# An eight-layer vision tower in float32: the dummy matmuls inside its nine norms are taken out

## The chip, the cores and the metric

The kernel runs as one program on the eight NeuronCores of one Trainium2 chip. The metric is the time of one execution in microseconds on the slowest of the eight cores; lower is better.

## The reference

Four images of 5 x 128 x 128 are cut into 256 patches each and projected to 256 features, a class token is put in front (257 tokens), and eight layers follow, each behind a layer norm and added to its input:

```python
h = _L0_tok_ref(x, L0_tok_W, L0_tok_gamma)           # patches @ W, normed, times gamma
h = jnp.concatenate([cls_tok (broadcast), h], axis=1)
h = h + _L0_attn_ref(_layernorm(h), ...)   # retention with decays, 16 heads, gate
h = h + _L0_ffn_ref(_layernorm(h), ...)    # shared expert and 8 experts, top 2
h = h + _L1_attn_ref(_layernorm(h), ...)   # rms norm, causal attention
h = h + _L1_ffn_ref(_layernorm(h), ...)    # 16 experts, top 4, gated
h = h + _L2_attn_ref(_layernorm(h), ...)   # attention, 16 heads of 16
h = h + _L2_ffn_ref(_layernorm(h), ...)    # 32 + 8 experts, top 6, gated
h = h + _L3_attn_ref(_layernorm(h), ...)   # selective state-space scan
h = h + _L3_ffn_ref(_layernorm(h), ...)    # 8 experts, top 1

def _layernorm(x, axis=-1, eps=1e-05):
    m = jnp.mean(x, axis=axis, keepdims=True)
    v = jnp.var(x, axis=axis, keepdims=True)
    return (x - m) / jnp.sqrt(v + eps)
```

The change touches the norms alone.

## The kernel before

Two cores share one image. Each core holds the state of its image in SBUF as `HT`, with features on the partitions (two blocks of 128, `C = 2`) and the 257 tokens, padded to 258, along the free dimension. All cores run the same program on their own data and do not wait for one another. In the last two stages a core finishes only 130 tokens of its own (`HO`, `OWN = 130`).

The work of every engine is written out by hand, stage after stage. For TensorE the order is: token projection (`tok_pe`), the tokens' norm (`tok_norm`), `a0_pe` (with norm `n0`), `f0`, `a1_pe` (`n1`), `f1`, `a2_pe` (`n2`), `f2`, `a3_pe` (`n3`), `f3`; each `f` stage has its own norm. These are the nine norms. An engine works through its list strictly in that order and waits on semaphores. Weights come through a ring of eight SBUF buffers that SyncE's queue fills ahead.

A norm is a relay between three engines, and nothing of another stage runs on TensorE meanwhile. TensorE multiplies the source with a matrix that gives the mean in every row (`ln_mean`, L209); VectorE subtracts it into `XC` (L243); ScalarE squares that into `SQ` (L222); TensorE multiplies the squares with the same matrix (L215, the variance); ScalarE makes the reciprocal root by Ln (L226) and Exp (L229); VectorE multiplies (L235 or L237) into `XN` or, in the stages that split float32 into a high and a low part, first into `xs` high; then TensorE starts on the stage's matmuls (L274 and L275 in most stages, L1801 behind `n3`, L741 in `f3`). The 258 tokens go in two halves of 129 columns, so L209 and L215 are four matmuls each; the last norm has one part of 130 columns, and two.

`keep_clock(pe, n)` (L182) issues `n` matmuls of 128 x 128 on the identity matrix, without a wait ahead of them, into a PSUM bank that is not in use; nobody reads their results. In the norm two stand behind the mean and six behind the variance. Others stand elsewhere: nine ahead of the token projection, three in `a0_pe` right behind `n0`, four to eleven at the ends of the stages, some between heads of the attentions, and four ahead of the last output matmuls of `a3`. In the profile all have line L186. Each float32 matmul of the program gives two MATMUL records (and two weight loads, PEld), so that two dummies are 4 records and six are 12.

Of the kernel before, what the change touches and what calls it, by code (L numbers as in the profile page):

```python
# [95 lines left out]
def build(nc, dram, out):  # L96
# [7 lines left out]
    with ctx:  # L104
# [5 lines left out]
        def sem(name):  # L110
            if name not in sems:
                assert len(sems) < 157, sorted(sems)
                sems[name] = ctx.enter_context(nc.semaphore(name))
            return sems[name]
# [67 lines left out]
        def keep_clock(pe, n, x=ident, bank=7):  # L182


            for _ in range(n):
                pe.matmul(ps[:, bank, 0:P], x, x, start=True, stop=True)  # L186

        class Norm:
# [16 lines left out]
            def pe(self, pe):  # L205
                pe.wait_ge(*self.ready)
                for i, c in self.parts:
                    for k in range(C):
                        mm = pe.matmul(ps[:, i, 0:c.stop - c.start], mean_mat, self.src[:, k, c], start=(k == 0), stop=(k == C - 1))  # L209
                    mm.then_inc(sem("ln_mean"), 1)  # L210
                keep_clock(pe, 2)
                for i, c in self.parts:
                    pe.wait_ge(sem("ln_sq"), self.n + i)
                    for k in range(C):
                        mm = pe.matmul(ps[:, 2 + i, 0:c.stop - c.start], mean_mat, SQ[:, k, c], start=(k == 0), stop=(k == C - 1))  # L215
                    mm.then_inc(sem("ln_var"), 1)
                keep_clock(pe, 6)

            def act(self, act):
                for i, c in self.parts:  # L220
# [43 lines left out]
        def split3(pe, out, w, x, first, last):  # L264

            for n, (i, j) in enumerate(((0, 0), (0, 1), (1, 0))):
                mm = pe.matmul(out, w[i], x[j], start=(first and n == 0), stop=(last and n == 2))  # L267
            return mm

        def staged3(pe, jobs, low_ready):  # L270

            for out, pairs in jobs:
                for k, (w, x) in enumerate(pairs):
                    pe.matmul(out, w[0], x[0], start=(k == 0), stop=False)  # L274
                    pe.matmul(out, w[1], x[0], start=False, stop=False)  # L275
            low_ready()
            for out, pairs in jobs:
                for k, (w, x) in enumerate(pairs):
                    mm = pe.matmul(out, w[0], x[1], start=False, stop=(k == len(pairs) - 1))
            return mm  # L280
# [1994 lines left out]
```

## Time and profile before

| | |
|---|---|
| time before, median of three runs | 681.77 us (680.79 to 688.35) |
| the profiled execution's own time | 680.51 us |
| span of its slowest core (core 6) | 679.0 us |
| spans of the eight cores | 669.6 to 679.0 us |
| mean granted TensorE clock of the cores | 0.969 to 0.982 |
| TensorE matmul busy, core 6 | 615.2 us, 91% of the span |
| VectorE, ScalarE, GpSimdE busy | 425.9, 322.7, 140.5 us |

The span runs from a core's first to its last instruction; some 1.5 us lie around it. The granted clock is the share of TensorE's full clock that the chip let through: 1.00 is 2.4 GHz and 0.50 is 1.2 GHz. A PE record's own length includes the time in TensorE's pipeline, so that one record of 128 columns reads 0.28 us while the next one starts 0.12 us later; steps between starts, not lengths, say how fast the engine works.

### The profile page before, as it was taken

To read this page: it belongs to the slowest core of one execution; us is meant where nothing else is said; L and a number is where in the kernel's file an instruction comes from. 1 tells how busy PE (TensorE), PEld (TensorE's weight loads), DVE (VectorE), ACT (ScalarE), POOL (GpSimd) and SP (SyncE) were. 2 spreads that over 40 slices of the span, in tenths; PEclk is the share of its full clock that TensorE was granted. 3 is DMA by queue.
4 is the path that set the end of the run, shared out by engine and by line. 5 is a ranking of instruction groups with operands and counts; after the bars stand their busy time and mean duration, and the time that the engine had idled before them with its cause. 6 is when DMAs were issued, how large, how long until landed. Compare 5 with 4: busy or idle time off the path is not lost.

```text
span 679.0 us, 15988 instructions; the slowest of 8 cores (669.6 to 679.0 us)
## 1 busy us (share of the span) xinstructions
PE 615.2 (91%) x5333; PEld 570.2 (84%) x5333; DVE 425.9 (63%) x1024; ACT 322.7 (48%) x806; POOL 140.5 (21%) x166
## 2 busy tenths in 40 slices
PE   6899998699999999897899999997798899989997
PEld 5799888699999989786898866787798788878997
DVE  1677757667787467675996267565798547981101
ACT  2823226354364156454655256454465477633341
POOL 0122110002534000001731000000753036660100
PEclk8999899988999999999899999998699999999999
DMA  8613342653333035436214440116743310105930
GB/s 242 228 65 128 127 153 94 251 193 125 135 103 105 3 125 187 173 146 210 99 56 175 155 141 1 63 64 174 273 160 125 125 63 1 64 0 167 281 145 9
DMA packets 14285, 87.17 MB, mean 128 GB/s; under 512 B 1596, under 2 KB 2046, under 8 KB 6142
## 3 DMA queue, kind: packets, MB, share of 16 engines
q1 hardware_dynamic: 12656, 77.90, 33.1%
q10 hardware_dynamic: 1550, 8.26, 4.0%
q8 instruction: 45, 0.74, 0.4%
q14 instruction: 34, 0.28, 0.1%
HBM read 85.95 MB, written 0.20 MB: 127 GB/s over the span
## 4 chain that ended last, share of the span: by engine, by line
PE 68%; DVE 10%; issue 9%; ACT 7%; DMA 5%; ACTq 1%; POOL 0%; DVEq 0%; SPq 0%; POOLq 0%
PE ps L267 29%; PE ps L741 4%; PE ps L1148 4%; PE ps L186 4%; PE ps L400 2%; PE ps L1859 2%; DMA f_rows<-cwt 2%; DVE hb L2006 1%; DMA vecs<-in_vecs 1%; PE ps L439 1%; PE ps L1515 1%; PE ps L1493 1%; PE ps L215 1%; PE ps L1326 1%; PE ps L1302 1%
## 5 line engine op out<-in xcount | busy, mean ns | idle before, releaser
L186 PE MATMUL ps<-consts 128*128 128x128 f32 x382 | 54.4, 283 | 1.7 <-DVE HT L1429 1.6
L186 PEld LDWEIGHTS ps<-consts 128*128 128x128 f32 x382 | 47.9, 194 | 8.8 <-issue 8.5
L1255 POOL TENSOR_TENSOR HT<-HT,f0scaled 128x516 f32<-128x516 f32 x8 | 27.0, 3373 | 106.0 <-DVE f0scaled L1209 105.8
L2006 DVE TENSOR_TENSOR_SCAN hb<-dA,h,ps 128x256 f32<-128x256 f32 x64 | 42.4, 723 | 6.9 <-PE ps L1869 5.0
L1171 ACT ACTIVATE f0raw<-ps 128x516 f32<-128x516 f32 x36 | 21.9, 608 | 51.8 <-PE ps L267 44.9
L1072 POOL TENSOR_TENSOR f2prod<-f2prod,f2rowsa 128x258 f32<-128x258 f32 x16 | 13.3, 867 | 115.8 <-DMA f2rowsa<-f_rows 115.8
L1176 ACT ACTIVATE f3hid<-ps,vecs 128x130 f32<-128x130 f32 x64 | 20.1, 365 | 32.9 <-PE ps L741 32.9
L1859 PE MATMUL ps<-dg,dt 128*128 128x256 f32 x128 | 33.5, 384 | 0.9 <-DVE hb L2006 0.9
L1207 DVE SCALAR_TENSOR_TENSOR f3scaled<-ps,vecs,f3rows 128x130 f32<-128x130 f32 x16 | 4.8, 348 | 44.0 <-PE ps L1148 33.1
L1939 ACT ACTIVATE dA<-d,a3c 128x256 f32<-128x256 f32 x64 | 28.3, 500 | 8.1 <-DVE hb L2006 7.5
L1072 POOL TENSOR_TENSOR f1prod<-f1prod,f1rowsa 128x516 f32<-128x516 f32 x8 | 11.5, 1470 | 98.4 <-DMA f1rowsa<-f_rows 98.4
L222 ACT ACTIVATE SQ<-XC 128x258 f32<-128x258 f32 (+1 forms) x17 | 7.0, 418 | 50.1 <-DVE XC L243 49.8
L741 PE MATMUL ps<-XN,ring 128*128 128x130 f32 x256 | 30.0, 275 | 0.3 <-DVE XN L235 0.3
L1148 PE MATMUL ps<-f3hid,ring 128*128 128x130 f32 x256 | 30.0, 274 | 0.0
L741 PEld LDWEIGHTS ps<-XN,ring 128*128 128x128 f32 x256 | 29.2, 190 | 0.5 <-issue 0.5
L1148 PEld LDWEIGHTS ps<-f3hid,ring 128*128 128x128 f32 x256 | 29.3, 190 | 0.0
L267 PE MATMUL ps<-xshi,f0wu0hi 128*128 128x258 f32 x76 | 22.5, 296 | 7.2 <-ACT f0raw L1171 7.2
L267 PE MATMUL ps<-f0hid0hi,f0wd0hi 128*128 128x258 f32 x80 | 23.5, 294 | 2.2 <-DVE f0scaled L1209 2.2
L1010 ACT ACTIVATE f1sig<-ps,vecs 128x258 f32<-128x258 f32 x32 | 15.3, 478 | 21.3 <-PE ps L267 19.1
L1859 PEld LDWEIGHTS ps<-dg,dt 128*128 128x128 f32 x128 | 22.0, 190 | 3.7 <-issue 1.4
L1045 DVE SCALAR_TENSOR_TENSOR f1prod<-ps,vecs,f1sig 128x258 f32<-128x258 f32 x32 | 15.3, 478 | 15.0 <-ACT f1sig L1010 15.0
L1047 DVE TENSOR_TENSOR f2prod<-ps,f2sig 128x258 f32<-128x258 f32 x32 | 13.4, 419 | 16.4 <-ACT f2sig L1010 16.4
(600 smaller groups left out, 2215.6 us busy)
## 6 DMA issues: line engine op xcount, KB each, us to landing
ring<-in_w_f_up SPq DMA_DIRECT2D x33, 1024.0 KB, 5.6
ring<-in_w_f_dn SPq DMA_DIRECT2D x25, 1024.0 KB, 6.7
ring<-in_w_a SPq DMA_DIRECT2D x8, 706.0 KB, 17.2
ring<-in_w_a SPq DMA_DIRECT2D x8, 577.5 KB, 4.5
f2rowsb<-f_rows ACTq DMA_DIRECT2D x1, 2193.0 KB, 20.7
f2rowsa<-f_rows ACTq DMA_DIRECT2D x1, 1806.0 KB, 13.3
ring<-in_w_a SPq DMA_DIRECT2D x4, 384.0 KB, 3.9
f1rowsb<-f_rows ACTq DMA_DIRECT2D x1, 1032.0 KB, 10.5
```

The source lines that it names most:

```text
L186: pe.matmul(ps[:, bank, 0:P], x, x, start=True, stop=True)
L267: mm = pe.matmul(out, w[i], x[j], start=(first and n == 0), stop=(last and n == 2))
L741: mm = pe.matmul(self.bank(u * f.groups + g, i), raw("f3_up", u)[:, col:col + P], XN[:, k, 0:w], start=(k == 0), stop=(k == C - 1))
L1010: act.activation(self.sig[G % 2], self.bank(G, 0), ACT.Silu, bias=bias).then_inc(self.sem("sig"), 1)
L1072: pool.tensor_tensor(q, q, over(cwb, f.groups), ALU.mult).then_inc(self.sem("raws"), 1)
L1148: mm = pe.matmul(out, raw("f3_dn", u)[:, col:col + P], self.hid[u % 2][0][:, m, :], start=first, stop=last)
L1171: act.activation(self.raw[G % 3], self.bank_pair(G), ACT.Silu).then_inc(self.sem("sig"), 1)
L1176: ins = act.activation(self.hid[u % 2][0][:, m, :], self.bank(G, i), ACT.Relu, bias=vec("f3_b1")[:, u * f.mt + m:u * f.mt + m + 1])
L1255: pool.tensor_tensor(self.h[:, :, 0:w], self.h[:, :, 0:w], self.scaled[u % 2], ALU.add).then_inc(self.sem("added"), 1)
L1859: mm = pe.matmul(state_in(q)[:, :, t * P:(t + 1) * P], dt3[ct % 2][:, t, :], dg3[:, t, 2 * j:2 * j + 2, :], start=True, stop=True)
L1939: e = act.activation(dA3[q % DA][:, i, :], d3[:, ct, 1:N], ACT.Exp, scale=a3c[:, col:col + 1])
L2006: ins = dve.tensor_tensor_scan(hb3[q % HB][:, i, :], dA3[q % DA][:, i, :], state_in(q)[:, i, :], h03[:, ct, n:n + 1], ALU.mult, ALU.add)
```

## The change

Both calls of `keep_clock` in `Norm.pe` are removed. In nine norms that is 72 matmuls, 144 of the MATMUL records. Nothing else differs: the other dummies, the three in `a0_pe` behind `n0` among them, stay, and no wait, buffer or order of another engine is touched.

```diff
--- before.py
+++ after.py
@@ -208,13 +208,11 @@
                     for k in range(C):
                         mm = pe.matmul(ps[:, i, 0:c.stop - c.start], mean_mat, self.src[:, k, c], start=(k == 0), stop=(k == C - 1))
                     mm.then_inc(sem("ln_mean"), 1)
-                keep_clock(pe, 2)
                 for i, c in self.parts:
                     pe.wait_ge(sem("ln_sq"), self.n + i)
                     for k in range(C):
                         mm = pe.matmul(ps[:, 2 + i, 0:c.stop - c.start], mean_mat, SQ[:, k, c], start=(k == 0), stop=(k == C - 1))
                     mm.then_inc(sem("ln_var"), 1)
-                keep_clock(pe, 6)
 
             def act(self, act):
                 for i, c in self.parts:
```

## Rows read from the trace of the kernel before

**Rows 1.** The page: the span, and the group of the dummy matmuls.

```profile
span 679.0 us, 15988 instructions; the slowest of 8 cores (669.6 to 679.0 us)
...
L186 PE MATMUL ps<-consts 128*128 128x128 f32 x382 | 54.4, 283 | 1.7 <-DVE HT L1429 1.6
```

**Rows 2.** Spans of cores 5 and 6, and their mean granted TensorE clock.

```profile
core 5: 669.6 us, clock 0.982
core 6: 679.0 us, clock 0.969
```

**Rows 3.** Timeline, PE: norm ahead of `f1` (start, length, records, idle before it).

```profile
285.28 1.13 PE L209 MATMUL ps<-HT,consts 128*128 128x129 f32 x8 [1.01 <-DVE HT L1429]
286.25 0.61 PE L186 MATMUL ps<-consts 128*128 128x128 f32 x4
287.16 1.13 PE L215 MATMUL ps<-SQ,consts 128*128 128x129 f32 x8 [0.30 <-ACT SQ L222]
288.12 1.50 PE L186 MATMUL ps<-consts 128*128 128x128 f32 x12
290.16 0.36 PE L274 MATMUL ps<-xshi,f1wu0hi 128*128 128x258 f32 x1 [0.54 <-DVE xshi L235]
```

**Rows 4.** Timeline, PE: norm `n3` and the first matmuls behind it.

```profile
538.01 1.13 PE L215 MATMUL ps<-SQ,consts 128*128 128x129 f32 x8 [0.30 <-ACT SQ L222]
538.98 1.50 PE L186 MATMUL ps<-consts 128*128 128x128 f32 x12
542.24 3.71 PE L1801 MATMUL ps<-XN,ring 128*128 128x257 f32 x16 [1.76 <-DVE XN L1973]
```

**Rows 5.** Timeline, PE: the last norm, ahead of `f3`.

```profile
612.63 0.61 PE L186 MATMUL ps<-consts 128*128 128x128 f32 x4
613.99 0.68 PE L215 MATMUL ps<-SQ,consts 128*128 128x130 f32 x4 [0.75 <-ACT SQ L222]
614.51 1.50 PE L186 MATMUL ps<-consts 128*128 128x128 f32 x12
616.33 1.13 PE L741 MATMUL ps<-XN,ring 128*128 128x130 f32 x8 [0.32 <-DVE XN L235]
```

**Rows 6.** Timeline, PE: the first two norms, the tokens' and `n0`.

```profile
13.27 2.06 PE L209 MATMUL ps<-HT,consts 128*128 128x129 f32 x8 [3.12 <-DVE HT L476]
...
16.59 2.06 PE L215 MATMUL ps<-SQ,consts 128*128 128x129 f32 x8 [0.40 <-ACT SQ L222]
18.44 1.78 PE L186 MATMUL ps<-consts 128*128 128x128 f32 x12
20.98 1.13 PE L209 MATMUL ps<-HT,consts 128*128 128x129 f32 x8 [0.76 <-DVE HT L308]
...
22.86 1.13 PE L215 MATMUL ps<-SQ,consts 128*128 128x129 f32 x8 [0.30 <-ACT SQ L222]
23.82 2.17 PE L186 MATMUL ps<-consts 128*128 128x128 f32 x18
27.00 0.36 PE L274 MATMUL ps<-xshi,wh 128*128 128x258 f32 x1 [1.00 <-ACT xshi L501]
```

**Rows 7.** Stretches, core 6: length, busy time and records by engine, then granted clock.

```profile
12.30:19.00 6.70, 5.33 (x23) 5.09 (x24) 2.34 (x7) 4.25 (x11) 0.00 (x0) 0.50 0.97 304
...
155.60:159.00 3.40, 3.40 (x18) 3.40 (x17) 3.40 (x5) 0.00 (x0) 1.48 (x1) 0.51 0.00 0
159.00:163.00 4.00, 4.00 (x35) 4.00 (x34) 1.39 (x3) 0.00 (x0) 0.00 (x0) 1.00 0.51 164
285.30:290.20 4.90, 4.07 (x33) 3.75 (x33) 2.01 (x7) 1.98 (x6) 0.00 (x0) 1.00 0.82 304
```

**Rows 8.** Timeline, PE: an idle stretch inside stage `f0`.

```profile
151.60 0.28 PE L267 MATMUL ps<-xshi,f0wu1lo 128*128 128x258 f32 x1
154.07 0.36 PE L267 MATMUL ps<-f0hid0hi,f0wd0hi 128*128 128x258 f32 x1 [2.19 <-DVE f0scaled L1209]
```

**Rows 9.** Stretches, core 1: the same place.

```profile
154.80:158.10 3.30, 3.30 (x18) 3.30 (x17) 3.30 (x5) 0.00 (x0) 1.68 (x1) 0.50 0.00 0
```

## The prediction, made before the changed kernel ran

> **What bounds the kernel now.** I read the page first. TensorE is busy through most of the 679.0 us span [rows 1] and the chain that ended last lies mostly on it, so what slows TensorE lengthens the run. The dummies are 382 of its records [rows 1]; 144 of them go. The question is whether these 144 stand in anybody's way, and what they do for the clock.
>
> Next I read the list of cores, since all eight run the same program on data of their own and differ mainly in the clock. Core 5 had a mean clock of 0.982 and took 669.6 us, core 6 had 0.969 and took 679.0 us [rows 2]. A mean of 0.982 with levels 1.0 and 0.5 means 2 x 0.018 x 669.6 = 24.1 us at the low level; 0.969 means 42.1 us. So 18.0 us more at 1.2 GHz went with 9.4 us more of time: 0.52 us for each. The work is bound to TensorE wherever the clock falls, and the low stretches are paid nearly in full.
>
> Then the norms, one by one, in TensorE's timeline. A norm is a relay, and TensorE waits in it twice: for the squares, and for the normed data. The dummies fill these waits.
>
> **Do the dummies delay anything?** In the norm ahead of `f1` [rows 3] the two behind the mean start at 286.25 and step by 0.12 us, so they are over near 286.8; the variance starts at 287.16, on ScalarE's squares. The six behind the variance start at 288.12 and are over near 289.6; the stage's first matmul starts at 290.16, on VectorE's `xs`. TensorE is idle ahead of both (0.30 and 0.54 us by the rows, which count the modelled ends). The norms of `f0`, `n1`, `n2` and `f2` have the same steps to within 0.1 us; one of the five stands here. Behind `n3` it idles for 1.76 us [rows 4], in the last norm for 0.75 and 0.32 us [rows 5], and in the two norms at the start for 0.40, 0.76, 0.30 and 1.00 us [rows 6]. In every place another engine releases the matmul behind the dummies, and the dummies are through before that. Taking them out gains nothing: I put the direct gain at 0. Its upper bound is a few hundredths of a microsecond in each of 18 places, under 1 us in all.
>
> **What is left uncovered.** Without the dummies TensorE has nothing between its last real matmul and the next. By the starts of the removed and the following records:
> - five norms (`f0`, `n1`, `f1`, `n2`, `f2`): 287.16 - 286.25 = 0.9 us behind the mean, 290.16 - 288.12 = 2.0 us behind the variance [rows 3];
> - `n3`: the same 0.9 us, then 542.24 - 538.98 = 3.3 us [rows 4], since two copies and a masked copy on VectorE follow the norm there;
> - the last norm: 613.99 - 612.63 = 1.4 us, 616.33 - 614.51 = 1.8 us, with only half as many real matmuls between [rows 5];
> - the tokens' norm and `n0`: 20.98 - 18.44 = 2.5 us and 27.00 - 23.82 = 3.2 us, less the three dummies that stay behind `n0` (6 of the 18 records, 0.7 us) [rows 6].
>
> With the dummies the clock stayed at 1.00 through such a norm in its stretch from 285.30 [rows 7]. What does it do without? The nearest row is inside stage `f0`, where no dummy stands: TensorE has its last matmul at 151.60 and the next at 154.07, 2.19 us idle [rows 8], among full work on both sides. Behind it the clock stands at 0.51 from 155.60 to 159.00 [rows 7]. On core 1 the same thing, 0.50 from 154.80 [rows 9]. The other six cores show it too: an idle of 2.07 to 2.19 us there, and a low stretch behind it, eight of eight. So an idle of 2.2 us can bring the clock down, and the five norms have one of 2.0 with a shorter one of 0.9 close ahead of it.
>
> **The price of a fall.** In the low stretch [rows 7] TensorE was busy throughout its 3.40 us, with records at half the rate, so 1.7 us of time are lost; by the slope over the cores it is 0.52 x 3.4 = 1.8 us. I take 1.8. Half of it, 0.9, is the lower bound, where part of the low stretch falls into the wait itself. Where work behind it is thin the stretch lasts longer: 6.7 us at the start, from 12.30 [rows 7], 3.5 us of loss.
>
> **The sum.**
> - Start, tokens' norm and `n0`. The clock is already low here from 12.30 to 19.00, and the mean or variance of four matmuls takes 2.06 us in place of 1.13 [rows 6, 7]. In this execution the dummies behind the tokens' variance are the work during which the clock rose: it is 1.00 for all of `n0`. Without them nothing continuous runs until 27.00. I take it that the clock stays low until the stage's matmuls have run for a while: 2 x 0.93 = 1.9 us on `n0`'s mean and variance, and one fall's price, 1.8, or half as much again on the matmuls behind. I take 4.2 us; between 1.8 (the clock still rises inside the norms) and 6.
> - The five norms: an idle of 2.0 next to the 2.19 that made it fall; but a little shorter, and with no such place in the trace before that would tell how often it suffices. I take a fall in half of them, 2.5 x 1.8 = 4.5 us; between 0 and 5 x 1.8 = 9.
> - `n3`: 3.3 us idle, the longest of all; 1.8 us, between 0.9 and 3.5.
> - The last norm: 3.2 us of two waits with 0.5 us of work between; 1.8 us, between 0 and 3.5.
> - The slowest core. If half of the norms fall, they are not the same ones on each core, so the spread between cores widens, and the time is that of the slowest: 0.5 us.
>
> Together 4.2 + 4.5 + 1.8 + 1.8 + 0.5 = 12.8 us. Against the profiled execution's own 680.51 us this gives 693.3. The median of the three runs is 681.77, 1.3 us above it, and the lowest 680.79, 0.3 above it; I add 0.2 and predict **693.5 us**, 1.7% slower. A measurement of this kernel can tell about 1%, 6.8 us, from no change.
>
> Nothing takes this back later. The waits for expert weights' rows in the `f` stages begin when TensorE has come to its transposes in its own order, so a TensorE that is late makes them late; the slope of 0.52 over whole cores says the same.
>
> **The rivals.**
> *The clock holds (not slower).* What removes the cost is that the norms' own mean and variance matmuls count as enough. For it: the idle stretches are short, 0.9 and 2.0 us, and before the change an idle of 1.76 us behind `n3` [rows 4] did not bring a fall. Against it: that idle had 12 dummy records right ahead of it, and eight falls of eight at 2.1 to 2.2 us speak the other way. It decides on whether the clock stays at 1.00 behind the five norms and in the start. Price: 0 to +2 (one fall, at `n3`), 680.5 to 683 us.
>
> *Only the long idle stretches count.* The five norms keep the clock; the start (4.2) and `n3` (1.8) do not: +6.0, about 687 us, within the 1%. It would come from the fall in `f0` having its cause in something besides its 2.19 us. [...] The falls at 2.19 us [rows 8, 9] are why I hold it for the less likely.
>
> *Every norm falls, and for long.* If the clock needs full work to rise again and the work behind a norm is thin (in the `f` stages the narrow router matmuls stand behind the first few), a fall costs 3.5 us as at the start: 7 x 3.5 + 4.2 = 29 us, 709; with half of them long, about 703. For it: 6.7 us at the start [rows 7]. Against it: behind most norms TensorE works on without a wait.
>
> **How the numbers follow.** The forecast (+7 to +18) has 0.67, the clock holds 0.08, only long stretches 0.13, long falls everywhere 0.10, and 0.02 is for a gain from something that I do not see. The bounds of the terms give +2.7 at the bottom (1.8 + 0 + 0.9 + 0) and +22 at the top (6 + 9 + 3.5 + 3.5). Leaving out the first rival and half of the last, the range is **685 to 702 us**. Faster by over 1%: 0.02. Within 1% (up to 688.6): the first two rivals, 0.21, and the low edge of the forecast, 0.02: 0.23. Slower by over 1%: 0.75.
>
> **What the changed profile would show.** In the timeline, each real matmul of a norm that runs at the full clock starts as long after its releaser as before, so the direct gain is 0. Mean and variance of `n0` take 2.06 us each. Behind `n3` and the last norm, a stretch at 0.5. Behind two or three of the other five, too. The mean granted clocks drop from 0.969 to 0.982 to some 0.94 to 0.96, and each core's span grows by half of its new low time. I am wrong if the clock of the norms stays at 1.00, if low stretches come but spans do not follow (then some other engine bounds those places), or if spans grow while the clocks do not.

## The result, and the profile after

The changed kernel's median is 699.0 us over four runs (694.02 to 716.66), beside 681.62 us before (680.79 to 688.35, four runs). The run of 716.66 us, and one of 731.38 beside the four, had one die at a lower clock than the other, and such runs are left out of every comparison below. The other three took 694.02, 697.59 and 700.42 us; their ratio to the kernel before is 1.0209, with a 95% interval from 1.0109 to 1.0308. So the change makes the kernel slower; whether by more than 2% the interval leaves open. The median lies inside the range given and above the 693.5 us forecast: 17.4 us of loss where 11.7 were forecast. The profiled execution took 697.59 us.

The page of the profiled execution, its slowest core (core 3), with the mean clocks of two cores of the list behind it:

```profile
span 696.0 us, 15700 instructions; the slowest of 8 cores (682.5 to 696.0 us)
...
PE 618.8 (89%) x5189; PEld 572.7 (82%) x5189; DVE 425.7 (61%) x1024; ACT 323.5 (46%) x806; POOL 140.9 (20%) x166
...
PEclk8699988889999999888799899989899999998999
...
L186 PE MATMUL ps<-consts 128*128 128x128 f32 x238 | 34.8, 284 | 1.7 <-DVE HT L1427 1.6
```

```profile
core 3: 696.0 us, clock 0.930
core 4: 682.5 us, clock 0.952
```

There are 144 fewer records of L186 than in [rows 1], and yet TensorE is busy for 618.8 us, longer than before (615.2): what is left of its work takes more time. PEclk is the granted clock in 40 slices of the span, in tenths. Core 4, the fastest, had a mean of 0.952 and core 3 one of 0.930, where cores 5 and 6 had 0.982 and 0.969 [rows 2].

TensorE's timeline at the norm ahead of `f1`, beside [rows 3]:

```profile
287.00 1.13 PE L209 MATMUL ps<-HT,consts 128*128 128x129 f32 x8 [1.01 <-DVE HT L1427]
288.87 1.13 PE L214 MATMUL ps<-SQ,consts 128*128 128x129 f32 x8 [0.74 <-ACT SQ L220]
291.79 0.55 PE L272 MATMUL ps<-xshi,f1wu0hi 128*128 128x258 f32 x1 [1.79 <-DVE xshi L233]
```

The real matmuls follow each other as before: the variance 1.87 us behind the mean (before 287.16 - 285.28 = 1.88), the first matmul of the stage 2.92 us behind the variance (before 3.00; both kernels have 2.9 to 3.0 on the other cores too, but for one core of the changed kernel). The direct gain is 0, as forecast, to within 0.1 us. The rows behind the norm changed: the first L272 reads 0.55 us in place of 0.36.

Stretches of core 3 (length, then busy time and records of PE, PEld, DVE, ACT, POOL, then the granted clock, the DMA share, GB/s), beside [rows 7]. In order they lie right behind the norm of `f0`, in the norm of `f1`, right behind it, and behind `n3` and the last norm:

```profile
100.30:110.50 10.20, 9.68 (x45) 9.71 (x46) 4.12 (x12) 4.33 (x8) 0.00 (x0) 0.50 0.19 67
286.90:291.30 4.40, 2.26 (x16) 1.94 (x16) 1.51 (x10) 1.98 (x6) 0.00 (x0) 1.00 0.68 240
291.50:301.60 10.10, 9.81 (x46) 9.84 (x47) 3.64 (x15) 3.46 (x6) 0.00 (x0) 0.50 0.24 98
554.40:557.60 3.20, 3.20 (x9) 2.48 (x8) 0.17 (x2) 1.92 (x3) 0.00 (x0) 0.50 0.00 0
629.40:636.10 6.70, 6.47 (x30) 6.50 (x31) 1.18 (x9) 1.26 (x4) 0.00 (x0) 0.50 0.02 4
```

In the norm ahead of `f1` the clock still is at 1.00. Right behind it, it is 0.50 for 10.1 us, with TensorE busy for 9.81 of them; the same behind `f0`'s norm. Behind `n3` and behind the last norm there are low stretches too, beside [rows 4] and [rows 5] in the timeline:

```profile
549.63 1.13 PE L214 MATMUL ps<-SQ,consts 128*128 128x129 f32 x8 [0.74 <-ACT SQ L220]
553.87 5.39 PE L1799 MATMUL ps<-XN,ring 128*128 128x257 f32 x16 [3.10 <-DVE XN L1971]
```

```profile
627.29 0.68 PE L214 MATMUL ps<-SQ,consts 128*128 128x130 f32 x4 [1.19 <-ACT SQ L220]
629.63 2.07 PE L739 MATMUL ps<-XN,ring 128*128 128x130 f32 x8 [1.66 <-DVE XN L233]
631.50 1.71 PE L697 MATMUL ps<-wr_all,XN 128*128 128x8 f32 x8
```

The 16 records of L1799 took 5.39 us (before 3.71), the first eight of L739 took 2.07 (before 1.13).

Over the eight cores, the time between the first mean matmuls of consecutive norms tells what each stage cost. The means of eight cores in the profiled executions:

| from, to | before, us | after, us | difference | at the low clock, us per core, before and after |
|---|---|---|---|---|
| start to norm of `f0` | 96.2 | 95.8 | -0.4 | 7.3, 14.5 |
| norm of `f0` to `n1` | 127.9 | 129.9 | +2.0 | 9.4, 17.5 |
| `n1` to norm of `f1` | 58.1 | 58.7 | +0.6 | 0, 1.3 |
| norm of `f1` to `n2` | 90.4 | 93.0 | +2.6 | 6.0, 16.6 |
| `n2` to norm of `f2` | 63.6 | 64.6 | +1.0 | 0, 2.1 |
| norm of `f2` to `n3` | 95.4 | 97.1 | +1.6 | 8.1, 13.2 |
| `n3` to last norm | 76.5 | 80.4 | +3.8 | 1.7, 11.5 |
| last norm to end | 67.0 | 71.1 | +4.1 | 1.0, 9.3 |
| mean span | 675.2 | 690.5 | +15.4 | 33.4, 86.1 |

A low stretch begins between the variance and 2.5 us behind the stage's first matmul in 8 of 8 cores at `f0`, 3 at `n1`, 8 at `f1`, 4 at `n2`, 7 at `f2`, 8 at `n3` and 8 at the last norm. They last from 3.4 to 13.7 us, 33 of these 46 for 6.8 or 10.2. The stage times repeat to about 1 us: a later kernel with the same code up to `n3` ("The late norms" below) has them within 0.6 us of these, but for the one from the norm of `f1` to `n2`, which is 1.2 us shorter there. So the +0.6 and the +1.0 behind `n1` and `n2` are hardly more than that.

### The profile page after: what moved, and what is told of

Same layout as the page of the kernel before. It is cut to its first block, busy times and chain, and to the rows that moved or that the text cites. A ratio compares the mean times of both kernels' runs of the same rounds, so it can differ in the third digit from the quotient of the medians.

```text
span 696.0 us, 15700 instructions; the slowest of 8 cores (682.5 to 696.0 us)
## 1 busy us (share of the span) xinstructions
PE 618.8 (89%) x5189; PEld 572.7 (82%) x5189; DVE 425.7 (61%) x1024; ACT 323.5 (46%) x806; POOL 140.9 (20%) x166
## 4 chain that ended last, share of the span: by engine, by line
PE 70%; DVE 8%; DMA 8%; issue 7%; ACT 6%; ACTq 1%; POOL 0%; DVEq 0%; SPq 0%; POOLq 0%
PE ps L265 30%; PE ps L186 4%; PE ps L739 3%; PE ps L1146 3%; DMA f_rows<-cwt 3%; PE ps L398 2%; PE ps L1857 2%; DMA f2rowsa<-f_rows 2%; PE ps L1491 2%; DVE hb L2004 1%; DMA vecs<-in_vecs 1%; PE ps L214 1%; PE ps L697 1%; PE ps L437 1%; PE ps L1513 1%
## 5 line engine op out<-in xcount | busy, mean ns | idle before, releaser
L186 PEld LDWEIGHTS ps<-consts 128*128 128x128 f32 x238 | 29.7, 191 | 8.8 <-issue 8.5
L186 PE MATMUL ps<-consts 128*128 128x128 f32 x238 | 34.8, 284 | 1.7 <-DVE HT L1427 1.6
L739 PE MATMUL ps<-XN,ring 128*128 128x130 f32 x256 | 32.5, 288 | 1.7 <-DVE XN L233 1.7
L739 PEld LDWEIGHTS ps<-XN,ring 128*128 128x128 f32 x256 | 31.6, 203 | 1.8 <-issue 1.8
L1070 POOL TENSOR_TENSOR f1prod<-f1prod,f1rowsa 128x516 f32<-128x516 f32 x8 | 11.5, 1470 | 103.6 <-DMA f1rowsa<-f_rows 103.6
L1043 DVE SCALAR_TENSOR_TENSOR f1prod<-ps,vecs,f1sig 128x258 f32<-128x258 f32 x32 | 15.4, 482 | 19.6 <-ACT f1sig L1008 19.5
L1008 ACT ACTIVATE f1sig<-ps,vecs 128x258 f32<-128x258 f32 x32 | 15.3, 478 | 24.3 <-PE ps L265 22.2
L1008 ACT ACTIVATE f2sig<-ps 128x258 f32<-128x258 f32 x32 | 12.4, 387 | 24.2 <-PE ps L265 17.9
## 6 DMA issues: line engine op xcount, KB each, us to landing
ring<-in_w_a SPq DMA_DIRECT2D x8, 706.0 KB, 17.4
f1rowsb<-f_rows ACTq DMA_DIRECT2D x1, 1032.0 KB, 11.5
```

Source lines behind the costliest of these rows:

```text
L739: mm = pe.matmul(self.bank(u * f.groups + g, i), raw("f3_up", u)[:, col:col + P], XN[:, k, 0:w], start=(k == 0), stop=(k == C - 1))
L1008: act.activation(self.sig[G % 2], self.bank(G, 0), ACT.Silu, bias=bias).then_inc(self.sem("sig"), 1)
L1070: pool.tensor_tensor(q, q, over(cwb, f.groups), ALU.mult).then_inc(self.sem("raws"), 1)
```

## The experiments

Each was run beside the kernel before, on the same chip. Since the spans of the eight cores of one execution differ by up to 20 us, I read the mean of the eight cores' spans, in the profiled execution and over the runs compared (their number in brackets), beside the ratio of the times. In the runs, the mean span of the kernel before was 675.2, 675.4 and 675.6 us on the three chips used.

| kernel | mean span, profiled | mean span, runs | ratio of times, 95% |
|---|---|---|---|
| before | 675.2 | 675.4 (25) | |
| changed | 690.5 | 689.5 (3) | 1.0209 (1.0109 to 1.0308) |
| without the two behind the mean | 674.8 | 674.4 (8) | 0.9997 (0.9962 to 1.0031) |
| without the six behind the variance | 683.5 | 684.7 (3) | 1.0138 (1.0031 to 1.0245) |
| without any in the first two norms | 674.8 | 675.0 (2) | |
| all there, but 8 columns each | 690.5 | 691.5 (3) | 1.0252 (1.0169 to 1.0335) |
| changed, last two norms' put back | 683.9 | 682.5 (6) | 1.0102 (1.0070 to 1.0134) |
| fewest: six in seven norms | 676.0 | 676.4 (11) | 1.0008 (0.9984 to 1.0032) |
| before, waits of the `f` stages filled | 672.3 | 671.7 (8) | 0.996 (0.993 to 0.999) |
| filled, none behind the mean, 12 in `n3` | 671.0 | 671.6 (6) | 0.9955 (0.992 to 0.9989) |

**Which half of the change.** First without the two behind the mean:

```diff
@@ Norm.pe
-                keep_clock(pe, 2)
```

> Only the two dummies behind the mean are gone from every norm; the six behind the variance stay. Theory A (a norm's cost comes from idle stretches of TensorE that add up to a fall of the clock, and the long one behind the variance carries it): what is uncovered is 0.9 us per norm, so the clock stays at 1.00 in the norms and the mean span of the eight cores stays within 1.5 us of 675.1. Rival B (it is the number of dummies that counts, a quarter of them gone, a quarter of the cost): mean span 3.8 us longer and clock falls in some of the norms. Rival C (the clock wants both waits covered): nearly the whole loss, mean span about 12 us longer.

The mean span did not grow (674.8, and 674.4 over eight runs, against 675.2 in both). Two rows of the list of cores, and on core 7 a norm (283.3 to 288.2) and the ten microseconds behind it:

```profile
core 3: 675.1 us, clock 0.987
...
core 7: 680.8 us, clock 0.970
```

```profile
283.30:288.20 4.90, 3.71 (x30) 3.38 (x31) 2.12 (x6) 1.98 (x6) 0.00 (x0) 1.00 0.71 274
288.20:298.20 10.00, 9.97 (x84) 9.78 (x84) 6.01 (x26) 6.23 (x12) 0.00 (x0) 1.00 0.26 97
```

The clock is 1.00 through both. Of 56 places (seven norms, eight cores) three have a low stretch, each of 3.4 us, that begins during the variance, ahead of the dummies that stay, and ends within 0.2 us of the stage's first matmul. Before, none of the 56 had one. In these three the six dummies do stand in the way: on core 1, ahead of `f0`, they run at the low clock and the stage's first matmul has to wait for them, 3.80 us behind the variance in place of 2.9:

```profile
101.17 1.58 PE L214 MATMUL ps<-SQ,consts 128*128 128x129 f32 x8 [0.74 <-ACT SQ L221]
102.55 2.73 PE L186 MATMUL ps<-consts 128*128 128x128 f32 x12
104.97 0.43 PE L273 MATMUL ps<-xshi,f0wu0hi 128*128 128x258 f32 x1
```

Three such delays do not show in the mean span. Theory A holds but for them; B and C fall.

Then without the six behind the variance:

```diff
@@ Norm.pe
-                keep_clock(pe, 6)
```

> Only the six dummies behind the variance are gone; the two behind the mean stay. Theory A: 2.0 us uncovered in five norms, 3.3 us behind n3, so nearly the whole loss: mean span 10 to 15 us longer, low stretches behind the norms of f0, f1, f2, n3 and f3 on most cores. Rival B (share of the dummies): three quarters, 11 us, which theory A's range holds, so only the run without the two behind the mean tells these apart. Rival C (both waits have to be uncovered before the clock falls): below 4 us.

Mean span 8.4 us longer (9.3 over three runs): more than half of the loss of 15.4, but below theory A's 10. Low stretches stand behind the norm of `f0` on eight of eight cores and behind `n3` on eight. The row behind `n3` on core 6, the slowest:

```profile
539.37 6.48 PE L1800 MATMUL ps<-XN,ring 128*128 128x257 f32 x16 [3.10 <-DVE XN L1972]
```

The 16 records took 6.48 us, in place of 3.71 [rows 4]. `n3` alone cost its 4.0 us here; the stage behind the last norm only 1.5 of 4.1, the one behind the norm of `f1` 0.7 of 2.6. So in those places the two behind the mean, worth nothing beside the six, save some of it. Rival C's limit of 4 us is passed, and B had already fallen. A was right on the kind and too high on the size: the halves do not add up, 0 and 8.4 (9.3 over the runs) make 15.4 (14.1 over the runs).

**The start.** Here `self.n > 3` leaves out the tokens' norm and `n0`.

```diff
@@ Norm.pe
-                keep_clock(pe, 2)
+                if self.n > 3:
+                    keep_clock(pe, 2)
...
-                keep_clock(pe, 6)
+                if self.n > 3:
+                    keep_clock(pe, 6)
```

> Dummies are gone only from the tokens' norm and n0; the seven norms behind keep theirs. The prediction had 4.2 us for this. The trace of the changed kernel has the first head's output matmul 2.0 us later (mean of eight cores), and the norm of f0 0.4 us earlier than before, since falls of the clock near 80 us, on five of eight cores before, are not there. Theory D (the start costs 2 us, and the missing falls near 80 us were chance): mean span about 2 us longer, or 0 to 3. Rival E (the start's delay moves the later falls away for good): mean span unchanged or up to 1 us shorter, and no fall near 80 us. Rival F (the prediction's term): 4 us longer.

The time is rival E's: mean span 0.4 us shorter (675.0 over two runs). The changed kernel's start on core 3, beside [rows 6], shows that the forecast's mechanism is there:

```profile
13.41 2.06 PE L209 MATMUL ps<-HT,consts 128*128 128x129 f32 x8 [3.18 <-DVE HT L474]
16.73 2.06 PE L214 MATMUL ps<-SQ,consts 128*128 128x129 f32 x8 [1.26 <-ACT SQ L220]
21.12 2.06 PE L209 MATMUL ps<-HT,consts 128*128 128x129 f32 x8 [2.33 <-DVE HT L306]
23.51 1.95 PE L214 MATMUL ps<-SQ,consts 128*128 128x129 f32 x8 [0.33 <-ACT SQ L220]
25.29 0.83 PE L186 MATMUL ps<-consts 128*128 128x128 f32 x6
28.46 0.42 PE L272 MATMUL ps<-xshi,wh 128*128 128x258 f32 x1 [2.35 <-ACT xshi L499]
```

Both norms run at the half clock here (on six of the eight cores; on cores 1 and 5 the clock fell only near 21 us, during `n0`), the variance of `n0` 1.95 us in place of 1.13, and the first projection starts at 28.46 (before 27.00) and steps at 0.22 us. Over the cores of this experiment the first head's output matmul starts at 43.0 us, against 41.0 before. But by the eighth head it is 93.8 against 94.1. Where it went, in stretches of core 6 of the experiment (76 to 92 us being heads six and seven):

```profile
13.50:26.00 12.50, 8.53 (x37) 7.73 (x36) 4.75 (x13) 8.17 (x25) 0.00 (x0) 0.50 0.99 321
76.00:92.00 16.00, 15.77 (x291) 14.23 (x289) 11.79 (x34) 4.39 (x9) 3.60 (x8) 1.00 0.42 152
```

The clock is 0.50 until 26 us, and from 76 to 92 us TensorE works almost without a pause, 15.77 us of 16. The same stretch of the kernel before, on core 1, and one row of its timeline on core 3:

```profile
76.00:92.00 16.00, 14.03 (x245) 12.66 (x244) 8.46 (x24) 3.51 (x7) 1.98 (x4) 0.79 0.20 69
```

```profile
79.66 0.27 PE L400 MATMUL ps<-q,k 64*128 64x1 f32 x2 [1.28 <-issue]
```

Before, TensorE stands still between 77.8 and 81 us, in the seventh head's scores, for 1.3 to 2.1 us from start to start on six of eight cores, waiting for nothing that the profile shows ("issue"), and on four of them the clock falls right behind it (0.79 on core 1; the fifth fall that the expectation counts is at 35.0 us, on core 0). In the experiment and in the changed kernel no core has that wait.

It would be natural to say that a kernel which is 2 us late comes to this place without a stop. The other traces speak against that. Here is when the first head's output matmul starts in each (mean of eight cores), and how many cores stop for 1.2 us or more at this same matmul:

| kernel | first head's output, us | cores that stop there |
|---|---|---|
| before | 41.0 | 6 |
| before, waits of the `f` stages filled | 41.8 | 8 |
| all there, but 8 columns each | 44.1 | 5 |
| without the two behind the mean | 41.9 | 0 (2 stop in the eighth head's scores) |
| without the six behind the variance | 42.3 | 0 |
| without any in the first two norms | 43.0 | 0 |
| changed | 43.0 | 0 |

The stop goes with the instructions that stand ahead of it and not with the time: the first three kernels have the same number of them, and the one with dummies of 8 columns is the latest of all and stops. One of its stops, on core 6:

```profile
80.73 1.13 PE L400 MATMUL ps<-q,k 64*32 64x32 f32 x18
83.42 0.37 PE L400 MATMUL ps<-q,k 64*128 64x1 f32 x2 [1.55 <-issue]
```

In every one of these stops a transfer of 16 KB on the queue for instructions (q8 on the profile's page) began 0.4 to 1.3 us ahead of it, so the loading of code is the suspect; but such a transfer comes some 45 times in a run, mostly without a stop, and none of this was tried by itself. So what is waited for stays open.

**Clock or queue.**

```diff
-        def keep_clock(pe, n, x=ident, bank=7):
+        def keep_clock(pe, n, x=ident, bank=7, w=P):
...
-                pe.matmul(ps[:, bank, 0:P], x, x, start=True, stop=True)
+                pe.matmul(ps[:, bank, 0:w], x, x[:, 0:w], start=True, stop=True)
...
-                keep_clock(pe, 2)
+                keep_clock(pe, 2, w=8)
...
-                keep_clock(pe, 6)
+                keep_clock(pe, 6, w=8)
```

> All dummies stay, at their places and with their weight loads of 128 columns, but each one in the norms moves 8 columns in place of 128. It tells the clock from the queue: Theory A (the dummies act through TensorE's work, and with 8 columns there is hardly any): the loss of the changed kernel, mean span 10 to 15 us longer and the same low stretches. Rival G (any instruction in TensorE's queue does it, for instance by keeping its sequencer or its weight loads going): the clock holds and the mean span stays within 2 us of 675.1.

The mean span is 15.3 us longer (16.3 over three runs against their own 675.2), as in the changed kernel. The norm of `f0` with the first matmuls behind it on core 6, and the stretch after that:

```profile
101.00:107.00 6.00, 5.05 (x45) 4.93 (x44) 3.06 (x8) 1.98 (x6) 0.00 (x0) 1.00 0.87 335
107.40:110.70 3.30, 3.30 (x17) 3.30 (x17) 0.37 (x2) 2.17 (x4) 0.00 (x0) 0.50 0.03 7
```

45 records and 5.05 us busy of 6.00 in the norm by the profile, and yet the clock is 0.50 behind it. So theory A holds, and G falls: dummies in the same places in the queue, with the same weight loads but 8 columns, do not hold the clock, and those of 128 columns do. "Busy" in this profile does not tell them apart. Low stretches stand at 45 of the 56 places, against 46 in the changed kernel. That the two totals agree to 0.1 us is in part chance: here the start costs 2.5 us (98.7 for 96.2), since the stop near 80 us is still there, and the rest 12.8, where the changed kernel has -0.4 and 15.8.

**The late norms.** `self.n >= 15` holds for `n3` and the last norm.

```diff
@@ the changed kernel's Norm.pe
+                if self.n >= 15:
+                    keep_clock(pe, 2)
...
+                if self.n >= 15:
+                    keep_clock(pe, 6)
```

> The changed kernel with the dummies of the last two norms, n3 and the one of f3, put back. In the traces the stages behind these two norms took 3.8 and 4.1 us longer (means of eight cores). Theory A (each norm's loss is its own): the two stages take the old time again, and mean span is 15.4 - 7.9 = 7.5 us above 675.1, that is 681 to 684. Rival K (the falls behind n3 are carried over from the earlier ones, by the changed position of everything that follows): more than half of the 7.9 us stays, mean span 687 or more.

```profile
span 690.8 us, 15764 instructions; the slowest of 8 cores (674.4 to 690.8 us)
```

```profile
core 0: 690.8 us, clock 0.943
...
core 5: 674.4 us, clock 0.971
```

The mean span is 683.9 us (682.5 over six runs), 6.7 us below the changed kernel (7.0 over the runs). The stages behind `n3` and the last norm take 76.9 and 67.8 us, 0.4 and 0.8 above before: each norm's loss is its own, and theory A holds. The earlier stages keep theirs (+2.3 and +1.4 behind the norms of `f0` and `f1`).

**The other direction.** If an uncovered wait costs, the kernel before has some as well, in the `f` stages [rows 8]. They were filled:

```diff
@@ Plain.pe
+                        if f.split:
+                            keep_clock(pe, {10: 5, 11: 18}.get(G, 0), bank=6)
                         self.wait(pe, "sig", G + 1 - f.bank_slots)
...
+                    if f.split and u == 2:
+                        self.wait(pe, "sig", 15)
+                        keep_clock(pe, 8, bank=0)
                     self.wait(pe, "taken", u - 1)
@@ Layer's pe for f1 and f2
+                            keep_clock(pe, {"f1": {17: 19}, "f2": {13: 6}}[self.p].get(G, 0), bank=4)
                             self.wait(pe, "sig", G - 2)
@@ its output
+                if self.p == "f2" and o == 0:
+                    keep_clock(pe, 10, bank=4)
+                if self.p == "f2" and o == 2:
+                    self.wait(pe, "sig", 15)
+                    self.wait(pe, "raw", 15)
+                    keep_clock(pe, 9, bank=6)
                 self.wait(pe, "wd", o + 1)
```

> The other direction: the kernel before, its norms untouched, with dummies added in the waits of the f stages that are uncovered there: 5 and 18 ahead of two hidden blocks of f0's third unit (waits of 1.6 and 5.0 to 5.4 us), 8 ahead of f0's third output (2.4 us), 19 ahead of f1's ninth unit (5.3 to 5.5 us), 6, 10 and 9 in f2 (1.5 to 2.3, 2.7 to 4.2, 2.3 to 3.8 us). Theory A (an uncovered wait of 2 us or more costs a fall, wherever it is): the falls near 130, 151, 316 and 465 to 490 us, on all eight cores before, go; the low time of these stages is 23.5 us per core in the mean, so at 0.3 to 0.5 us each the mean span is 7 to 11 us shorter. Rival H (those falls are paid inside waits that exist anyway, so covering them moves nothing): mean span within 2 us of 675.1 though the falls are gone. Rival I (the dummies stand in the way where a wait is shorter than they are): up to 3 us longer.

The page, and on core 5 TensorE's timeline at the filled waits of `f0`:

```profile
span 679.3 us, 16291 instructions; the slowest of 8 cores (667.1 to 679.3 us)
...
PEclk9999999999999999999999999999999999979899
```

```profile
127.67 1.27 PE L186 MATMUL ps<-consts 128*128 128x128 f32 x10
...
130.63 4.18 PE L186 MATMUL ps<-consts 128*128 128x128 f32 x36
136.07 0.36 PE L267 MATMUL ps<-xshi,f0wu0hi 128*128 128x258 f32 x1 [1.26 <-ACT f0raw L1183]
...
149.07 1.95 PE L186 MATMUL ps<-consts 128*128 128x128 f32 x16
151.34 0.36 PE L267 MATMUL ps<-f0hid0hi,f0wd0hi 128*128 128x258 f32 x1 [0.32 <-DVE f0scaled L1221]
```

No dummy is late: the engine still idles 1.26 and 0.32 us behind them, until the same releasers. The stretches of the three stages, of this kernel and then of the kernel before:

```profile
125.00:160.00 35.00, 33.25 (x278) 32.77 (x278) 23.66 (x41) 13.62 (x27) 3.14 (x2) 1.00 0.50 166
310.00:330.00 20.00, 16.82 (x134) 15.73 (x132) 13.05 (x16) 9.73 (x20) 12.68 (x9) 1.00 0.35 137
460.00:495.00 35.00, 30.08 (x245) 29.00 (x244) 25.31 (x44) 18.49 (x49) 19.14 (x22) 1.00 0.72 232
```

```profile
125.00:160.00 35.00, 26.62 (x184) 26.09 (x184) 23.48 (x40) 12.62 (x24) 3.12 (x2) 0.85 0.47 161
310.00:330.00 20.00, 13.20 (x92) 12.20 (x91) 12.83 (x17) 10.73 (x23) 10.13 (x8) 0.91 0.54 178
460.00:495.00 35.00, 27.16 (x180) 26.54 (x179) 22.70 (x40) 15.87 (x43) 16.17 (x19) 0.80 0.68 217
```

The clock is 1.00 where it was 0.85, 0.91 and 0.80. Over the eight cores the low time falls from 33.4 to 13.6 us. The mean span falls by 2.8 us only (3.7 over eight runs against 25), 0.14 to 0.19 us for each. By stages it falls by more where the dummies went in, 3.5 us behind the norm of `f0` and 1.8 behind that of `f2` (none behind `f1`), that is 5.2 us for the 21.3 us of low time that went there, 0.25 for each; the start and the stages behind `n3` and the last norm took 2.3 us more, behind `n3` with 5.1 us of low time for 1.7. Why they did was not tried. This is between A and H: the falls go, and more of their cost than A took had been paid inside waits. A's size, 7 to 11 us, is refuted; the time is 0.4% shorter, clear of 1 in the interval.

**The fewest that hold it.**

```diff
@@ Norm.pe
-                keep_clock(pe, 2)
...
-                keep_clock(pe, 6)
+                if self.n > 3:
+                    keep_clock(pe, 6)
```

> 54 less 12 dummies stay: none behind the mean anywhere, none in the tokens' norm and n0, six behind the variance in the other seven norms. The runs with these parts alone left the mean span at 674.7 each. Theory A: they add up to nothing, mean span within 2 us of 675.1, no fall that begins between the variance and the first matmuls behind it. Rival J (each half was spare only while the other was there): mean span 4 us or more longer.

The mean span is 676.0 us (676.4 over eleven runs, 1.0 us above before; ratio 1.0008). The ratio of the times does not tell this kernel from the one before. The mean spans do: the eleven lie between 675.7 and 676.9, the 25 of the kernel before between 673.6 and 676.5, and the 1.0 us is some six times its standard error. 42 of the 72 dummies thus do all but about 1 us of the work. Two places of 56 have a low stretch, both beginning during the variance, as without the two behind the mean.

**The best of both.**

```diff
@@ Norm.pe of the filled kernel
-                keep_clock(pe, 2)
...
-                keep_clock(pe, 6)
+                keep_clock(pe, 12 if self.n == 15 else 6)
```

> The kernel with the filled waits, and two more edits from what the runs before showed: the two dummies behind the mean, worth nothing in the run without them, are gone, and n3 gets twelve behind the variance in place of six, since 2.0 us stay uncovered there and in the trace of the filled kernel three of eight cores fall right behind it, at 540 us, with low stretches of 3.4 us. Theory A: no fall within 10 us of n3's variance, the a3 stage back to 76 to 77 us from 77.6 in the mean, mean span 0.5 to 1.5 us below the filled kernel's (671.7 over its eight undisturbed runs), 670 to 671.5. Rival L (the cores still fall somewhere in a3, whose work is thin further on): mean span within 0.5 us of the filled kernel's. Rival J (the two behind the mean were spare only where the clock had margin): new falls at norms and 1 us or more longer.

```profile
core 2: 665.3 us, clock 0.986
...
core 7: 664.8 us, clock 0.996
```

The mean span is 671.0 us in the profile and 671.6 over six runs, against 671.7: rival L, no more than the filled kernel. No core falls within 10 us of `n3`'s variance, as theory A had it, but four of eight fall some 15 us behind it, each 1.1 to 1.5 us behind 24 records of 16 columns, which all eight cores run. The three falls near 540 us of the filled kernel, for which the twelve dummies were put in, lie there too, 11 us behind the stage's first matmul, and two more cores have theirs there at 547 us: the expectation had placed them wrongly. The ratio of 0.9955 is the best of all versions run, and not to be told from the filled kernel's 0.996.

## Why the prediction was right, and which of its steps were not

*The dummies stand in nobody's way.* Right at the full clock: the same steps from matmul to matmul, with and without them. Where the clock has fallen ahead of them they cost about 0.9 us (three places of 56 without the two behind the mean).

*The clock falls in the uncovered waits.* Right, and shown from two sides: dummies of 8 columns at the same places leave low stretches at 45 of the 56 places, against 46, and cost 12.8 us behind the start, against 15.8, and dummies in the waits of `f` stages take the falls there away. Of the five norms' 40 places 30 fell, where half were forecast.

*"The rival that only the long idle stretches count."* Wrong: 2.0 us with 0.9 us close ahead was enough on eight of eight cores at `f0` and at `f1`, though only on three and four at `n1` and `n2`, with the same two waits; what sets these apart was not tried. The Trainium skill (TensorE: Matmul & The Clock Gate, "Why this matters for your kernels") advises against long idle gaps between bursts of matmuls. By that advice alone one would leave these norms untouched, and here the measurement decides.

*"Every norm falls, and for long", the rival given 0.10.* It had the pattern better than the forecast: 46 of 56 places fell, 34 of them for 6.8 us or more. It had the price wrong: 15.4 us in all, not 29, since each microsecond at the low clock cost 0.29 us where it took 0.52.

*The start, 4.2 us.* Wrong: -0.4 us. Its mechanism came as told and cost 2.0 us at the first head, but the six-of-eight wait near 80 us, and the falls behind it, were gone and gave it back. The step that failed is "nothing takes this back later". It was not the delay that took them away: with dummies of 8 columns the start was 3.1 us late at the first head, the wait stayed on five cores, and the stage ended 2.5 us late. I had the low clock at 80 us in the trace and did not ask what it followed.

*The price of a fall, 1.8 us.* The term that was mis-sized. A fall behind a norm lasted mostly 6.8 or 10.2 us, not 3.4, and on the other side a microsecond at the low clock cost 0.29 us (15.4 for 52.7 more of them), not the 0.52 that two cores gave. The two errors went against each other: five norms 7.8 us for 4.5 forecast, `n3` 3.8 for 1.8, the last norm 4.1 for 1.8. In the two late stages TensorE has no slack behind the norm, and the price per low microsecond was 0.4 to 0.5 (3.8 for 9.8, 4.1 for 8.3); behind the norms of `f0` and `f1` it was 0.25. There part of a slow stretch falls into waits that are there anyway: summed over the rows from 4 us behind the variance to the next norm, TensorE's idle time fell by 0.9 and 1.0 us in these two stages and by 0.3 behind `n3`.

*The slope of 0.52.* Taken from the fastest and the slowest core alone, and so biased: over all eight cores of 25 runs of the kernel before, the fitted slope is 0.39, and taking 19.8 us of low time away in the filled kernel gave 0.14 per microsecond (0.25 in the filled stages by themselves). It was a correlation, and the cores differ for other reasons too: in the filled kernel they span 667.1 to 679.3 us at clocks of 0.985 to 0.996.

*The sum.* 12.3 us without the share of the slowest core, measured 15.4; 0.5 for the slowest core, measured 17.0 - 15.4 = 1.6. That it came as near as this is luck: a term that was 4.6 too high stood beside three that were 7.6 too low.

Open: why a low stretch lasts 10.2 us behind `f0` and `f1`. TensorE was busy for nearly all of it, but twelve of its first records are router matmuls of 8 or 16 columns, and the run with dummies of 8 columns, and the falls right behind 16-column matmuls in the last kernel, make these the suspect. It was not tried by itself.

## What to carry to other kernels

In a relay between engines, look at what TensorE does in its waits before calling its filler matmuls waste: here two waits in each of nine norms, 0.9 us and 2 to 3 us long in most, cost 2% when left bare. Cover the longer wait of a pair first; leaving the shorter one bare cost nothing that the ratio of the times can tell once that was done. A low clock costs what TensorE's work behind it is worth, so price it stage by stage, and not by a slope over cores.

## What the runs showed that I had not expected

Dummy matmuls that load full weights and move 8 columns leave TensorE "busy" for 5.05 of 6.00 us and do not hold its clock. Two edits that cost 0 and 8.4 us by themselves cost 15.4 together. And a TensorE that ran 2.0 us late behind the first head was on time at 94 us, since a wait of 1.3 to 2.1 us that no record explains was gone; it went with the dummy instructions ahead of it, whatever the time at which TensorE came there.
